# Phases by bf16 piece matmuls on TensorE, read from PSUM, and a lighter GpSimd

**Trace summary.** The page is one execution under the profiler, slowest core; times in us unless marked ns, Lnnn a source line. Parts: engine busy times, 40 slices in busy tenths (PEclk is TensorE's granted clock), DMA queues, the critical chain, the costliest instruction groups (busy, mean ns, idle before and its releaser), DMA issues.

```text
span 1384.9 us, 15008 instructions
## 1 busy us (share of the span) xinstructions
PE 1017.7 (73%) x4514; PEld 437.5 (32%) x4544; DVE 1171.4 (85%) x2068; ACT 912.3 (66%) x1125; POOL 1285.9 (93%) x907
## 2 busy tenths in 40 slices
PE   5277667768777777877787877787787778786586
PEld 1133323333333333333333333333333333333232
DVE  4979889889889889888888988888988888898772
ACT  2767666776666677676677666667766667766730
POOL 5998999999999999999999999999999999999750
PEclk9668887887777777777777777777777777777765
DMA  2000000000000000010001010000101000000000
GB/s 66 23 16 23 27 22 14 19 28 27 28 28 8 20 27 28 27 27 19 17 20 28 27 27 27 9 19 27 28 28 27 15 20 20 20 20 12 11 13 8
DMA packets 38112, 31.09 MB, mean 22 GB/s; under 512 B 21072, under 2 KB 29776, under 8 KB 38032
## 3 DMA queue, kind: packets, MB, share of 16 engines
q1 hardware_dynamic: 36528, 29.76, 7.7%
q10 hardware_dynamic: 1504, 0.38, 0.1%
HBM read 25.93 MB, written 4.19 MB: 22 GB/s over the span
## 4 chain that ended last, share of the span: by engine, by line
POOL 83%; issue 10%; PE 4%; DVE 3%; SPq 0%; POOLq 0%; DMA 0%; ACT 0%; DVEq 0%; ACTq 0%
POOL wave L338 48%; POOL prod L348 20%; POOL rs L315 5%; POOL prod L351 3%; POOL weff L362 3%; POOL ve L313 2%; POOL xc L324 1%; DVE prod L896 1%; PE ff L696 1%; PE at L650 1%; POOL xn L328 1%; PE ff L684 0%; PE cv L558 0%; PE fr L662 0%; DVE gate_d L872 0%
## 5 line engine op out<-in xcount | busy, mean ns | idle before, releaser
L338 POOL TENSOR_SCALAR wave<-xd,par 128x512 int32<-128x512 f32 x512 | 671.7, 1326 | 9.8 <-DVE xd L839 9.8
L896 DVE SCALAR_TENSOR_TENSOR prod<-wave,keep,env 128x512 f32<-128x512 f32 x512 | 499.5, 1015 | 21.8 <-ACT env L404 21.8
L474 ACT ACTIVATE wave<-wave 128x2048 f32<-128x2048 int32 x128 | 243.9, 1906 | 224.6 <-DVE wave L847 224.2
L348 POOL TENSOR_TENSOR prod<-prod 128x1024 f32<-128x1024 f32 x128 | 356.3, 2801 | 15.3 <-DVE prod L896 15.3
L404 ACT ACTIVATE env<-xd,keep 128x512 f32<-128x512 f32 x512 | 335.6, 710 | 0.4
L847 DVE TENSOR_SCALAR wave<-wave 128x2048 int32<-128x2048 int32 x128 | 217.7, 1702 | 1.3 <-POOL wave L338 1.3
L616 PE MATMUL acc<-prod,embg 128*64 128x256 f32 x512 | 95.8, 457 | 162.7 <-POOL prod L351 162.3
L650 PE MATMUL at<-qt,xt 64*128 64x512 f32 x256 | 179.4, 835 | 16.0 <-DVE qt L924 16.0
L449 ACT ACTIVATE att<-at 128x512 f32<-128x512 f32 x128 | 75.9, 593 | 105.7 <-PE at L650 77.4
L573 PE MATMUL cv<-h,w2s 128*64 128x256 f32 x640 | 121.9, 530 | 0.0
L662 PE MATMUL fr<-att,xn 128*64 128x256 f32 x512 | 121.9, 595 | 0.0
(11 more groups left out here) (95 smaller groups left out, 1450.9 us busy)
## 6 DMA issues: line engine op xcount, KB each, us to landing
wex<-in_wr SPq DMA_DIRECT2D x64, 129.0 KB, 2.0
xb<-in_x SPq DMA_DIRECT2D x64, 128.0 KB, 3.0
posb<-in_pos SPq DMA_DIRECT2D x32, 256.0 KB, 3.3
out_h<-res SPq DMA_DIRECT2D x32, 128.0 KB, 2.9
rid<-in_route SPq DMA_DIRECT2D x32, 0.0 KB
w2s<-in_w2t ACTq DMA_DIRECT2D x1, 160.0 KB, 2.2
wss<-in_ws ACTq DMA_DIRECT2D x1, 129.0 KB, 2.5
w1f<-in_w1e SPq DMA_DIRECT2D x1, 128.0 KB, 2.5
```

The source lines that it names most:

```text
L338: last = pool.tensor_scalar(wave[q.r][:, t, s, :].bitcast(I32), xd[q.r][:, t, :], par[q.r][:, t, INV + s:INV + s + 1], par[q.r][:, t, PHI: ...
L348: pool.tensor_tensor(prod[t][:, 0:2, :], prod[t][:, 0:2, :], prod[t][:, 2:4, :], ALU.add).then_inc(pair_summed, 1)
L474: act.activation(w, w.bitcast(I32), ACT.Sin, scale=TURN).then_inc(sin_done, 1)
L896: dve.scalar_tensor_tensor(out=prod[t][:, s, :], in0=wave[q.r][:, t, s, :], scalar=keep[:, t, AMP + s:AMP + s + 1], in1=env[u % NENV][:], ...
```

**Timings so far.**

| engine | busy us | share of span |
|---|---|---|
| POOL | 1285.9 | 93% |
| DVE | 1171.4 | 85% |
| PE | 1017.7 | 73% |
| ACT | 912.3 | 66% |

**Computes.**

```python
amps = emb[byte_sequence] * ctx[:, :, None]        # ctx: sigmoid of three 1-D convolutions over the one-hot bytes
center = byte_pos[None, :] + lp[..., 0] * 0.05
xd = continuous_positions[:, None, :] - center[..., None]
for s in range(4):
    width = abs_w * multiscale_widths[s] + 1e-05
    z = xd / width[..., None]
    basis = jnp.exp(-0.5 * z * z) * jnp.cos(phase[..., None] + TWO_PI * z)
    basis_total = basis_total + basis * (amp_scale[..., None] * scale_weights[s] ** 2)
h = jnp.einsum('bsp,bsd->bpd', basis_total, amps)  # the field
h = h + attention(layernorm(h))                    # sigmoid scores, 512 x 512 per row
h = h + ffn(layernorm(h))                          # 2 layers, one of 16 experts per 256 tokens
```

**Modification.** The phase of a unit becomes a product of matrices. A position and a parameter are each cut into three bf16 pieces; each scale takes 15 or 17 rows at a partition offset of 32 s, and two matmuls per unit (the first of 17 rows, with large constants that round the sum to whole turns; the second of 15 rows, with the negated pieces, on top of it) leave the fractional turn, negated, in PSUM, from which the sine is taken, two units at a time. The pieces of the positions are cut once and go through DRAM. The parameters' side is built per row by GpSimd (`kappas`), TensorE (`build_lt`) and VectorE (`copy_lt`). The squared distance is taken by ScalarE from the positions. The waves are held for one row only. The field's accumulator, every second bank of scores, and the second bank pair of the phases share PSUM. GpSimd adds scales 2 and 3 to scales 0 and 1 in three token tiles, TensorE contracts the two sums of each, and takes the fourth tile's four units as they are: ten field units. Two copies go from ScalarE to VectorE. The bodies of all engines are ordered anew.

```diff
...
+        def bank(name, n=1):
+            return ctx.enter_context(nc.psum_tensor(name, [P, n * 512], FP32))
+
+        pair_a = bank("pair_a", 2)
+        pair_b = bank("pair_b", 2)
+        at0 = bank("at0")
         fr = bank("fr")
-        at = [bank(f"at{k}") for k in range(2)]
+        cv = bank("cv")
         ff = bank("ff")
+        pairs = (pair_a, pair_b)
+        acc = pair_b[:, 0:S]
...
+            def store_pieces():
+                sp.wait_ge(pieces_cut, 2 * PIECES + 1)
+                for t in range(NT):
+                    for a in range(PIECES):
+                        for g in range(2):
+                            sp.dma_start(pieces[:, g, a, :, t, :], pp[t * B:(t + 1) * B, g, :, :]).then_inc(pieces_stored, 16)
+                sp.wait_ge(pieces_stored, STORED)
+                sp.wait_ge(sides_filled, 6)
...
+            def load_pieces(q):
+                if not q.here:
+                    return
+                if (q - 2).here:
+                    sp.wait_ge(phased, (q - 2).count(NPAIR))
+                for g in range(2):
+                    row = pieces[bass.ds(q.n, 1), g, :, :, :, :].rearrange("b a j t x -> (b a j) (t x)")
+                    for s in range(NSC):
+                        dst = rhs[q.r][g][s * GROUP + 1:s * GROUP + 1 + TAKEN, :, :].rearrange("p t x -> p (t x)")
+                        sp.dma_start(dst, row).then_inc(pieces_loaded[q.r], 16)
+
...
+            def kappas(q):
+
+                if not q.here:
+                    return
+                if (q - 2).here:
+                    pool.wait_ge(square_done, (q - 2).count(NT))
+                if (q - 1).here:
+                    pool.wait_ge(lt_built, (q - 1).count())
+                pool.wait_ge(par_made, q.count())
+                pool.tensor_tensor(ncen[q.r][:], par[q.par][:, :, NCEN], bytepos, ALU.subtract).then_inc(ncen_made, 1)
+                pool.wait_ge(ncen_made, q.count())
+                pool.tensor_tensor(nm[:], ncen[q.r][:], mid[:], ALU.add).then_inc(nm_made, 1)
+                pool.wait_ge(nm_made, q.count())
+                pool.tensor_tensor(kap[:], par[q.par][:, :, INV:INV + NSC],
+                                   nm[:].unsqueeze(2).broadcast_to([P, NT, NSC]), ALU.mult).then_inc(kap_made, 1)
+                pool.wait_ge(kap_made, q.count())
+                rest = kap
+                for j, first in enumerate((0, 10, 11)):
+                    if j > 0:
+                        pool.wait_ge(kap_rest, q.count(PIECES - 1, j))
+                    pool.tensor_copy(kp[:, :, :, first], rest[:]).then_inc(kap_cut, 1)
+                    if j < PIECES - 1:
+                        pool.wait_ge(kap_cut, q.count(PIECES, j + 1))
+                        pool.tensor_tensor(krest[:], rest[:], kp[:, :, :, first], ALU.subtract).then_inc(kap_rest, 1)
+                    rest = krest
+
+            def sum_pairs(q, t):
+
+                if not q.here:
+                    return
+                pool.wait_ge(prod_made, q.count(UNITS, (t + 1) * NSC))
+                pool.tensor_tensor(prod[:, t, 0:2, :], prod[:, t, 0:2, :], prod[:, t, 2:4, :], ALU.add).then_inc(pair_summed, 1)
...
-            def phase(q, t):
-
-                if not q.here:
-                    return
-                if (q - 2).here:
-                    pool.wait_ge(prod_made, (q - 2).count(UNITS, (t + 1) * NSC))
-                pool.wait_ge(xd_made, q.count(NT, t + 1))
-                for s in range(NSC):
-                    last = pool.tensor_scalar(wave[q.r][:, t, s, :].bitcast(I32), xd[q.r][:, t, :],
-                                              par[q.r][:, t, INV + s:INV + s + 1], par[q.r][:, t, PHI:PHI + 1],
-                                              ALU.mult, ALU.add)
-                last.then_inc(phase_made, 1)
-
-            def sum_scales(q, t):
-
-                if not q.here:
-                    return
-                pool.wait_ge(prod_made, q.count(UNITS, (t + 1) * NSC))
-                pool.tensor_tensor(prod[t][:, 0:2, :], prod[t][:, 0:2, :], prod[t][:, 2:4, :], ALU.add).then_inc(pair_summed, 1)
-                if t < NSUM:
-                    pool.wait_ge(pair_summed, q.count(NT, t + 1))
-                    pool.tensor_tensor(prod[t][:, 0, :], prod[t][:, 0, :], prod[t][:, 1, :], ALU.add).then_inc(scale_summed, 1)
...
             def body(i):
-                for t in range(NT):
-                    sum_scales(i, t)
+                sum_pairs(i, 0)
+                kappas(i + 2)
+                sum_pairs(i, 1)
                 sum_experts(i - 1)
+                sum_pairs(i, 2)
                 rstd(i - 1, mv2, ve2, rs2, aggr2, var2, rstd2)
-                for t in range(2):
-                    phase(i + 2, t)
                 rstd(i, mv1, ve1, rs1, aggr1, var1, rstd1)
                 field_norm(i)
-                for t in range(2, 4):
-                    phase(i + 2, t)
             steps(body)
...
+                        act.wait_ge(square_done, q.count(NT))
+                        act.wait_ge(par_made, q.count())
                     if u >= NENV or (q - 1).here:
                         act.wait_ge(prod_made, q.count(UNITS, u + 1 - NENV))
-                    act.activation(env[u % NENV][:], xd[q.r][:, t, :], ACT.Exp,
-                                   scale=keep[:, t, NHALF + s:NHALF + s + 1]).then_inc(env_made, 1)
-
...
+            def square(q):
+
+                if not q.here:
+                    return
+                if (q - 1).here:
+                    act.wait_ge(env_made, (q - 1).count(UNITS))
+                act.wait_ge(ncen_made, q.count())
+                act.wait_ge(pos_loaded[q.r], q.turn * 16)
+                for t in range(NT):
+                    act.activation(sq[:, t, :], posb[q.r][:], ACT.Square, bias=ncen[q.r][:, t:t + 1]).then_inc(square_done, 1)
+
+            def sine(q, pairs_now):
+
+                if not q.here:
+                    return
+                for k in pairs_now:
+                    t, s = k // 2, 2 * (k % 2)
+                    if (q - 1).here:
+                        act.wait_ge(prod_made, (q - 1).count(UNITS, 2 * k + 2))
+                    act.wait_ge(phased, q.count(NPAIR, k + 1))
+                    act.activation(wave[:, t, s:s + 2, :].rearrange("p s x -> p (s x)"), pairs[k % 2][:], ACT.Sin,
+                                   scale=TURN).then_inc(sin_done, 1)
...
             def body(i):
-                envelope(i, range(0, 4))
-                inputs(i - 1)
-                envelope(i, range(4, 5))
-                gate_taps(i)
-                envelope(i, range(5, 9))
+                gate_exponent(i)
+                envelope(i, range(0, 3))
                 sigmoid(i - 1, 0)
-                envelope(i, range(9, 10))
-                gate_exponent(i)
+                envelope(i, range(3, 5))
                 sigmoid(i - 1, 1)
-                envelope(i, range(10, 12))
+                envelope(i, range(5, 8))
                 sigmoid(i - 1, 2)
-                envelope(i, range(12, 14))
+                envelope(i, range(8, 11))
                 sigmoid(i - 1, 3)
-                envelope(i, range(14, 16))
-                gelu1(i + 2)
+                envelope(i, range(11, 16))
+                gelu1(i + 1)
+                square(i + 1)
                 gelu2(i + 1)
-                for t in range(3):
-                    sine(i + 1, t)
-                token_inputs(i - 1)
-                square(i + 1)
-                sine(i + 1, 3)
+                sine(i + 1, range(0, 4))
+                inputs(i)
+                sine(i + 1, range(4, 8))
             steps(body)
...
+            def build_lt(q):
+
+                if not q.here:
+                    return
+                if (q - 3).here:
+                    pe.wait_ge(hm_made, (q - 3).count())
+                pe.wait_ge(par_made, q.count())
+                pe.wait_ge(kap_cut, q.count(PIECES))
+                pe.matmul(fr[:], tabr[:].rearrange("c s g -> c (s g)"), hot[q.hot][0:NCLS, 3:3 + S], start=True, stop=False)
+                for t in range(NT):
+                    last = pe.matmul(fr[:, t * P:(t + 1) * P], kp[:, t, :, :].rearrange("p s g -> p (s g)"), identb[:],
+                                     start=False, stop=(t == NT - 1))
+                last.then_inc(lt_built, 1)
+
+            def phase(q, k):
+
+                if not q.here:
+                    return
+                t, s = k // 2, 2 * (k % 2)
+                if k == 0:
+                    pe.wait_ge(lt_made, q.count())
+                    pe.wait_ge(pieces_loaded[q.r], q.turn * 16 * 2 * NSC)
+                if k == 1:
+                    if (q - 1).here:
+                        pe.wait_ge(ft_made, (q - 1).count())
+                    if (q - 2).here:
+                        pe.wait_ge(att_made, (q - 2).count(NT))
+                if k >= 2 or (q - 1).here:
+                    pe.wait_ge(sin_done, q.count(NPAIR, k - 1))
```

(222 more changed lines are left out.)

290 lines of the change are left out of this document (154 added, 136 removed).

**Outcome.** The kernel now needs 23.0% more time.

The changed kernel takes 1703.37 us in the median of four runs (1692.05 to 1711.77), against 1385.48 us before (four runs): 1.230 times the time, 95% interval 1.220 to 1.241. That is 318 us slower, and above the stated range.

The account below looks back on a forecast made before the run. The prediction took a loop through the engines, last sine to last sine, to bound each row at 42 to 45 us, against 41.0 before. Its sum was 32 x 43.5 + 75 = 1467 us, range 1330 to 1570.

Parts of the forecast that it names:

- the stated range: Whole kernel: 1330 to 1570 us around 1467; slower by over 2% 0.48, within 2% 0.2, faster by over 2% 0.32.
- GpSimd and VectorE stop being limits: Per batch row: POOL falls from some 33 us to 16 to 18 us, VectorE loses about 9 us; neither limits.
- The new order makes a loop: One wave buffer and the field's accumulator in the phases' second bank pair make row i+1's sines follow row i's products.
- Its length, 42 to 45 us: Loop per batch row, last sine to last sine: 27 us through the second convolution, then 15 to 18; before 41.0.
- From the last sine to the end of the field: First part of the loop: envelopes and tanh 15.4 us, products and third pair sum about 19, field on PE at 23.
- for the second convolution 4: TensorE's second convolution behind the field: 4 us, ending 27 us after the last sine.
- for the phase steps with the norm and the feed-forward work between them 15 to 18: Last part of the loop: eight phase-and-sine steps of 1.1 us, with norm chain and feed-forward matmuls between, 15 to 18 us.
- table load, 16 envelopes and four tanh: Start of the loop after the last sine: table load, 16 envelopes of 0.71 us and four tanh, 15.4 us.
- The fill, 75 us beside the rows: Filling and draining around the 32 rows: 75 us in the sum, about 70 us before the change.
- 1467 us in all: Whole kernel: 32 x 43.5 + 75 = 1467 us.
- The strongest way to the other side: Products at 0.70 us, field following, phases fully overlapping: loop of 39 us, 1325 us in all; faster by over 2% 0.32.

**Why the prediction was wrong.**

**The main cause of the slowdown is TensorE's clock.** In the changed kernel TensorE has little to do while the norm of the field is computed (1.47 us busy in 2.70, then 0.07 in 1.30), the granted clock falls to half, and the work that follows runs at 1.2 GHz for 30.7 us of a row of 51.3 us, up to the next row's field; much of it lies on the chain that sets the row. With eight bf16 matmuls per row put into two waits of TensorE, whose result nothing reads, the kernel took 1484.1 us instead of 1703.4: 219 of the 318 us came back by adding work. The same eight with one row of the array instead of 128 took 1711.4 us, and the clock stayed at half. That separates the clock from the order and from the waiting. In the kernel before, the clock fell as well, but TensorE did not set its row: it took 1387.0, 1379.1 and 1389.0 us at mean granted clocks of 0.75, 0.80 and 0.80.

The Trainium skill, "TensorE: Matmul & The Clock Gate", section "What's actually happening", says that the throttled state is the default and that activity releases it; the run with eight full matmuls agrees (mean granted clock 0.68 without them, 0.83 with them).

Point by point:

- *GpSimd and VectorE stop being limits: right.* Busy 1285.9 to 578.4 us, and 1171.4 to 798.6 us.
- *The new order makes a loop, last sine to last sine, through products, field, second convolution and phase steps: right.* The timeline after shows it in that order, 51.3 us long.
- *Its length, 42 to 45 us: this is the step that failed.* From the last sine to the end of the field 23 us were forecast, and it took 27.5 (750.1 to 777.6); for the second convolution 4, and it took 2.3; for the phase steps with the norm and the feed-forward work between them 15 to 18, and it took 21.4 (780.0 to 801.4). The sum has no term for the clock, though TensorE's steps lie on the loop. The feed-forward input, the query and a feed-forward layer took 2.07, 1.97 and 2.08 us; with the clock kept up they took 1.12, 1.07 and 1.13 us, the stretch to the end of the field 23.1 us, and the phase steps with the rest between them 16.0 us, both as forecast, and the loop 41.6 us. So the parts of the loop were right, and what was mis-sized is the two of them that the clock lengthens, by 4.5 us and by 3 to 6 us. (A small slip beside it: table load, 16 envelopes and four tanh were put at 15.4 us, and the means of the kernel before add up to 15.0.) The profile before held the warning: its granted clock was 0.75 in the mean, 0.50 in some windows of 3 us and 1.00 in others, and in it the feed-forward input took these same 2 us (in its timeline: `734.67 2.07 PE L684 MATMUL ff<-yt,wis 64*128 64x512 f32 x2`).
- *The fill, 75 us beside the rows, as before the change: nearly right.* The trace is some 312 us longer, of which 31 gaps between rows make 297.8 (1558.7 against 1260.9 us), the front 9.0 and the end 5.4. The loop is nearly all of it.
- *1467 us in all.* With the eight matmuls the kernel took 1484.1 us, close to it, but in part by chance: its mean row of 43.3 us, against 43.5 forecast, is made of rows of 41.6 us and of rows that the clock still lengthened.
- *The strongest way to the other side: products at 0.70 us, phases side by side, field right behind, 39 us.* The first two came about in part: the products' mean fell from 1015 to 856 ns, and the four matmuls of a phase step took 0.60 us at full clock. The field did not follow: VectorE stood 6.6 us waiting for the last value product, which stands behind field units in TensorE's list.

**What is left at a higher clock is the order.** With the eight matmuls the quickest rows are 41.6 us apart, against 41.0 in most rows of the kernel before. So the 22 us per row taken off GpSimd (707 us over 32 rows) and the 12 us off VectorE bought no shorter row. Moving two small TensorE items, the field's transpose and the parameters' matmuls, ahead of the second convolution took the kernel with the eight matmuls from 1484.1 to 1427.3 us, with no work removed; 0.9 us per row of it, some 27 us, shows in rows of the same granted clock (41.6 to 40.7 us), and the rest lies in rows with a changed clock and at the two ends.

**Two rivals explain little or nothing.** One is that GpSimd's 5.3 us of parameter work between the pair sums holds up the loop: moved behind them, it saved nothing (1714.7 us), since the pair sums then ran beside the products, whose mean rose from 856 to 1122 ns. Whether the row would be shorter without that work was not measured. The other is that the phases' own matmuls are the cost: with half as many again the kernel took 1738.0 us, 35 us more, so about 70 of the 318 us for those of the change, by an estimate.

Open: what the row would take at full clock throughout without extra work, and why the clock still fell in some rows of the kernel with eight matmuls. Those rows took 47 to 48 us at a mean granted clock of 0.70 to 0.75, where the rows of 41.6 us had 0.92.

**What to carry to other kernels.**

Taking work from the engine that is busiest helps only if no loop through the others is as long: write down the loop that the new order closes (here through one wave buffer, a shared accumulator and TensorE's list) and add it up, before adding up the busy times. Add TensorE's steps at the clock that the new order will leave them: where the list waits for a norm or a copy, the steps behind it may run at 1.2 GHz, as they did here, and a busy share of 84% does not tell. A cheap test is to put a few dense matmuls, read by nobody, into the wait, with a control of one row; if the time falls with the first and not with the second, and the steps behind them get shorter, the clock was the cause.

**What the runs showed of the hardware.**

- TensorE can be busy by the profile and remain at half clock: 15.76 us of 15.80 busy at a granted clock of 0.50, in the run with eight one-row matmuls. The Trainium skill, "TensorE: Matmul & The Clock Gate", section "HAM oscillation — how this bites in real kernels", tells of idle gaps that bring the clock down; the changed kernel's trace shows such a fall (0.07 us busy in the 1.30 us in which it began), and the run with one-row matmuls shows that busy time by itself neither kept the clock up nor undid the fall.
- Products with two SBUF inputs on VectorE and pair sums on GpSimd hold each other up: with the parameters' work behind the pair sums a product took 735 ns at the least and 2851 ns at the most, and most pair sums 2.8 us, where 2.35 us was the least. The Trainium skill, "SBUF — State Buffer", section "Summary: rules for kernel authors", says that the second of two such instructions waits until the first is done; the longest product agrees: it began 0.5 us into a pair sum of 2.81 us and ended 0.55 us behind it.
- Matmuls of 17 rows at different partition offsets ran side by side: the two phase steps that stand next to each other in TensorE's list, eight matmuls at four offsets, were done in 0.62 us at full clock (739.61 to 740.23 us, in the kernel with eight extra matmuls), where eight of the first convolution's, as many columns wide and up to 128 rows, took 2.27 us there.
